# Self attention of a decoder layer: per-head maxima in a ring of three banks, a fourth score bank, and another row order in the stack transfers

**Trace summary.** How to read it: one execution, slowest core, us unless ns; L and a number is a source line. 1 busy time by engine, 2 the same in 40 slices (tenths; PEclk the granted TensorE clock), 3 DMA queues, 4 the chain that set the end, 5 groups by cost and what they waited for, 6 DMA issues and landing times.

```text
span 970.0 us, 15336 instructions
## 1 busy us (share of the span) xinstructions
PE 844.4 (87%) x5182; PEld 525.0 (54%) x5183; DVE 533.2 (55%) x852; ACT 480.5 (50%) x1223; POOL 307.4 (32%) x734
## 2 busy tenths in 40 slices
PE   4939898888888877779999999998789969999996
PEld 2615443333333332354557565574667857888885
DVE  5506757777776740073555646555244656666662
ACT  1321146666666665325663644643124536666672
POOL 6250032233133223078553544544000600000057
PEclk9979959999999996789999999998989989999998
DMA  7424311111111000280000000000000283588234
GB/s 221 175 65 136 129 41 39 38 59 49 48 41 58 11 2 1 101 301 1 2 1 1 1 1 1 1 1 1 0 1 1 99 321 114 194 293 288 73 104 152
DMA packets 47010, 76.75 MB, mean 79 GB/s; under 512 B 5280, under 2 KB 35040, under 8 KB 45408
## 3 DMA queue, kind: packets, MB, share of 16 engines
q1 hardware_dynamic: 31200, 54.79, 17.2%
q10 hardware_dynamic: 14208, 16.92, 5.1%
q0 software_dynamic: 1536, 4.20, 1.3%
HBM read 52.95 MB, written 22.68 MB: 78 GB/s over the span
## 4 chain that ended last, share of the span: by engine, by line
PE 64%; DMA 9%; DVE 8%; ACT 8%; POOL 5%; issue 4%; SPq 2%; ACTq 0%; DVEq 0%; POOLq 0%
PE ps L947 56%; DMA kst<-qk_parts 7%; ACT probs L754 4%; PE ps L1198 3%; DVE nmax L1484 3%; POOL xn_all L659 2%; ACT px L807 1%; PE ps L954 1%; POOL expert_rows_in L650 1%; SPq L426 1%; POOL x_all L666 1%; PE ps L1038 1%; PE ps L1369 1%; DVE nmx L1552 1%; DVE stats L1413 1%
## 5 line engine op out<-in xcount | busy, mean ns | idle before, releaser
L1484 DVE TENSOR_REDUCE nmax<-ps 128x2 f32<-128x1024 f32 (+1 forms) x192 | 180.2, 957 | 99.0 <-PE ps L947 96.2
L754 ACT ACTIVATE probs<-ps 128x512 f32<-128x512 f32 (+3 forms) x384 | 167.8, 489 | 116.3 <-PE ps L947 111.2
L589 POOL TENSOR_SCALAR_AFFINE_SELECT probs<-probs 128x128 f32<-128x128 f32 x256 | 73.2, 294 | 244.7 <-ACT probs L754 239.8
L807 ACT ACTIVATE px<-ps,nmx 128x154 f32<-128x154 f32 x256 | 96.2, 388 | 94.5 <-DVE nmx L1552 94.5
L630 POOL TENSOR_SCALAR px<-px,rsx 128x128 f32<-128x128 f32 x256 | 91.4, 378 | 112.6 <-DVE rsx L1568 112.4
L947 PE MATMUL ps<-qst,kst 50*128 50x512 f32 (+3 forms) x384 | 91.9, 476 | 38.6 <-ACT probs L754 37.2
L947 PEld LDWEIGHTS ps<-qst,kst 50*128 50x128 f32 x384 | 38.6, 198 | 139.8 <-ACT probs L754 111.3
L1743 DVE TENSOR_TENSOR wgu_l<-wgu,wgu_h 128x2048 fp32r<-128x2048 f32 x31 | 71.1, 2293 | 63.0 <-ACT wgu_h L871 63.0
L947 PE MATMUL ps<-probs,vp 128*32 128x512 f32 (+3 forms) x768 | 95.7, 576 | 0.0
L947 PE MATMUL ps<-kst,qst 48*128 48x512 f32 (+3 forms) x384 | 72.0, 376 | 19.3 <-DMA kst<-qk_parts 16.3
L871 ACT CAST wgu_h<-wgu 128x2048 fp32r x31 | 59.1, 1906 | 28.4 <-issue 23.4
(11 more groups left out here) (206 smaller groups left out, 1479.2 us busy)
## 6 DMA issues: line engine op xcount, KB each, us to landing
wgu<-wgu_dram SPq DMA_DIRECT2D x16, 1024.0 KB, 5.7
qk_parts<-qp ACTq DMA_DIRECT2D x16, 512.0 KB, 4.0
wdn<-wdn_dram SPq DMA_DIRECT2D x16, 512.0 KB, 6.8
qst<-qk_parts SPq DMA_DIRECT2D x16, 256.0 KB
kst<-qk_parts SPq DMA_DIRECT2D x16, 256.0 KB
expert_rows_in<-zeros SPq DMA_DIRECT2D x31, 128.0 KB, 3.2
expert_rows_out<-yo ACTq DMA_DIRECT2D x31, 128.0 KB, 1.8
xg<-expert_rows_in ACTq DMA_DIRECT2D x27, 128.0 KB, 2.2
```

Source lines behind the costliest of these rows:

```text
L589: pool.affine_select(out=t, in_=t, compare_op=ALU.is_ge, fill=0.0, base=0, pattern=[[1, P]], channel_multiplier=-1).then_inc(cut_ready, 1)
L754: act.activation(probs[:, v % P_SLOTS, 0:n], ps[:, 4 + v % S_SLOTS, 0:n], ACT.Exp, scale=SELF_SCALE).then_inc(p_ready, 1)
L807: ins = act.activation(px[:, s, i, 0:SK], ps[:, bank + i % 2, i // 2 * SK:i // 2 * SK + SK], ACT.Exp, bias=nmx[:, s, i:i + 1], accum_out=s ...
L1484: dve.tensor_reduce(dst, ps[:, slot:slot + 2, 0:n], AX.X, ALU.max, negate=True).then_inc(m_taken, 1)
```

**Old kernel.**

| What | Before |
|---|---|
| Median of three runs | 977.38 us |
| Profiled execution, own time | 971.77 us |
| Its span in the trace | 970.0 us |
| TensorE busy | 844.4 us (87%) |
| VectorE busy | 533.2 us (55%) |
| ScalarE busy | 480.5 us (50%) |
| GpSimd busy | 307.4 us (32%) |
| Mean granted TensorE clock | 0.932 |

**Task.**

```python
def _L0_attn_ref(x, Wq, bq, Wk, bk, Wv, bv, Wo, bo):
    ...
    q = q.reshape(B, T, NH, HS).transpose(0, 2, 1, 3)   # k and v alike
    scale = 1.0 / np.sqrt(HS).astype(np.float32)
    att = jnp.einsum('bhqd,bhkd->bhqk', q, k) * scale
    causal = jnp.tril(jnp.ones((T, T), dtype=bool))
    att = jnp.where(causal[None, None], att, jnp.float32(-jnp.inf))
    att = jax.nn.softmax(att, axis=-1)
    y = jnp.einsum('bhqk,bhkd->bhqd', att, v)
    y = y.transpose(0, 2, 1, 3).reshape(B, T, C)
    return y @ Wo + bo
x = x + _L0_attn_ref(_layernorm(x, axis=-1), ...)
x = x + _L0_xattn_ref(_layernorm(x, axis=-1), ctx_768, ...)
x = x + _L0_ffn_ref(_layernorm(x, axis=-1), ...)
```

**Patch.** PSUM is divided anew. Scores get four banks (4 to 7) in place of three. The values' products go to bank 3. Banks 0 to 2 form a ring for maxima, turns and outputs: a half takes two banks of the ring, one for each head, and VectorE reduces each head with an instruction of its own, where one instruction had taken both. A turn or an output takes one bank. TensorE waits until as many uses are taken as its next banks need. In the stack transfers the source's dimensions are ordered rows, copies, elements (16 x 2 x 2048 where there are two copies) in place of copies, rows, elements; the order of the rows in the stacks changes with it, in queries and keys alike. Waits for the end of this work count uses; they are left out below.

```diff
...
 WORK_FIRST = [("max", 0, i) for i in range(NHALF)] + [("turn", 0, 0)]
 WORK_EARLY = [w for step in range(-AHEAD, 0) for w in slot_work(step) if w[0] == "max"]
 WORK_ALL = WORK_FIRST + WORK_EARLY + [w for step in range(NG * NST) for w in slot_work(step)] + [("out", NG - 1, 1)]
-SLOT_NO = {w: n for n, w in enumerate(WORK_ALL)}
-assert len(SLOT_NO) == len(WORK_ALL)
+
+
+M_BANKS = 3
+USES = [1 + (w[0] == "max") for w in WORK_ALL]
+USE_NO = {w: sum(USES[:n]) for n, w in enumerate(WORK_ALL)}
+USES_ALL = sum(USES)
+assert len(USE_NO) == len(WORK_ALL)
+O_BANK = 3
 
 GS = 3
-P_SLOTS, S_SLOTS = 8, 3
+P_SLOTS, S_SLOTS = 8, 4
 
 
 XH, XD = 16, 64
...
                             src = parts_d[part:part + 1, qk].to_broadcast((n, B, C, S))
                         else:
                             src = parts_d[part:part + n, qk]
-                        src = src[:, b].rearrange("x (g a d h) t -> g a x d (h t)", a=2, d=HD, h=HPAIR)[g % GH]
+                        src = src[:, b].rearrange("x (g a d h) t -> g a d x (h t)", a=2, d=HD, h=HPAIR)[g % GH]
                         for a in range(2):
                             sp.dma_start(st[s][HALF * a + HD * j:HALF * a + HD * (j + n), :, :].rearrange("p h t -> p (h t)").bitcast(F32), src[a]).then_inc(q_in[s], 16)
 
...
             def copy_output(g, qc):
 
                 act.wait_ge(pv_done, g * NST + (CB, NST)[qc])
-                act.copy(osb[:, qc, :], ps[:, 7, :]).then_inc(o_copied, 1)
+                act.copy(osb[:, qc, :], ps[:, O_BANK, :]).then_inc(o_copied, 1)
 
             for c in range(NCH):
                 act.wait_ge(hi_out[c], 32)
...
                         pe.wait_ge(v_taken, S // CT + 2 * (c - 1 - S // CT) + what + 1)
                     queries_keys(c, what, 4 + (2 + what) % 4)
 
-            def next_slot(work):
-
-                n = SLOT_NO[work]
-                if n >= 2:
-                    pe.wait_ge(m_taken, n - 1)
-                return 2 * (n % 2)
+            def next_banks(work, count):
+
+                n = USE_NO[work]
+                if n + count > M_BANKS:
+                    pe.wait_ge(m_taken, n + count - M_BANKS)
+                return [(n + a) % M_BANKS for a in range(count)]
 
             def max_half(g, i):
                 hp, qb, k0, n = HALVES[i]
                 s = g % GS
                 if i == 0:
                     pe.wait_ge(q_in[s], (g // GS + 1) * 16 * STACK_DMAS)
-                slot = next_slot(("max", g, i))
+                banks = next_banks(("max", g, i), 2)
                 diagonal = k0 + n == (qb + 1) * P
                 for a in range(2):
                     rows = slice(HALF * a, HALF * a + SROWS)
-                    ins = mm(ps[:, slot + a, 0:n], qst[s][rows, hp, qb * P:(qb + 1) * P], kst[s][rows, hp, k0:k0 + n], True, not diagonal)
+                    ins = mm(ps[:, banks[a], 0:n], qst[s][rows, hp, qb * P:(qb + 1) * P], kst[s][rows, hp, k0:k0 + n], True, not diagonal)
+                    if not diagonal:
+                        ins.then_inc(m_ready, 1)
                 if diagonal:
                     for r in range(2):
                         for a in range(2):
                             rows = slice(HALF * a, HALF * (a + 1))
-                            ins = mm(ps[:, slot + a, n - P:n], eye[rows, r, :], maskq[rows, r, :], False, r == 1)
-                ins.then_inc(m_ready, 1)
+                            ins = mm(ps[:, banks[a], n - P:n], eye[rows, r, :], maskq[rows, r, :], False, r == 1)
+                            if r == 1:
+                                ins.then_inc(m_ready, 1)
 
             def turn_max(g):
 
-                slot = next_slot(("turn", g, 0))
+                bank, = next_banks(("turn", g, 0), 1)
                 pe.wait_ge(nm_ready, g + 1)
-                pe.transpose(ps[:, slot, 0:P], nmax[:, g % 2, :], ident[:]).then_inc(m_ready, 1)
+                pe.transpose(ps[:, bank, 0:P], nmax[:, g % 2, :], ident[:]).then_inc(m_ready, 1)
 
             def turn_output(g, qc):
 
-                slot = next_slot(("out", g, qc))
+                bank, = next_banks(("out", g, qc), 1)
                 pe.wait_ge(o_copied, 2 * g + qc + 1)
                 for k in range(CB):
-                    ins = pe.transpose(ps[:, slot, k * P:(k + 1) * P], osb[:, qc, k * P:(k + 1) * P], ident[:])
+                    ins = pe.transpose(ps[:, bank, k * P:(k + 1) * P], osb[:, qc, k * P:(k + 1) * P], ident[:])
                 ins.then_inc(m_ready, 1)
 
             def scores(g, k, hp):
...
                 if k < NDIAG:
                     pe.wait_ge(cut_ready, g * (NDIAG * GH) + (k * GH + GH))
                 for h in range(GH):
-                    ins = mm(ps[VW * h:VW * h + VW, 7, q0 - qc * CT:CT], vp[s][:, kb, h, :], probs[:, (step * GH + h) % P_SLOTS, 0:n],
+                    ins = mm(ps[VW * h:VW * h + VW, O_BANK, q0 - qc * CT:CT], vp[s][:, kb, h, :], probs[:, (step * GH + h) % P_SLOTS, 0:n],
                              k in (0, CB), k in (CB - 1, NST - 1))
                 ins.then_inc(pv_done, 1)
 
...
 
             def take_half(g, i):
                 hp, qb, k0, n = HALVES[i]
-                used = SLOT_NO[("max", g, i)]
-                slot = 2 * (used % 2)
-                if k0 == 0:
-                    dst = nmax[:, g % 2, 0:NU].rearrange("p (a c) -> p a c", a=2)[:, :, hp * QB + qb]
-                else:
-                    dst = nmax2[:, g % 2, :].rearrange("p (a c) -> p a c", a=2)[:, :, hp * CB + qb - CB]
-                dve.wait_ge(m_ready, used + 1)
-                dve.tensor_reduce(dst, ps[:, slot:slot + 2, 0:n], AX.X, ALU.max, negate=True).then_inc(m_taken, 1)
+                for a in range(2):
+                    used = USE_NO[("max", g, i)] + a
+                    if k0 == 0:
+                        at = a * (NU // 2) + hp * QB + qb
+                        dst = nmax[:, g % 2, at:at + 1]
+                    else:
+                        at = a * (NU // 4) + hp * CB + qb - CB
+                        dst = nmax2[:, g % 2, at:at + 1]
+                    dve.wait_ge(m_ready, used + 1)
+                    dve.tensor_reduce(dst, ps[:, used % M_BANKS, 0:n], AX.X, ALU.max, negate=True).then_inc(m_taken, 1)
                 if i == NHALF - 1:
                     dve.wait_ge(m_taken, used + 1)
                     low = nmax[:, g % 2, 0:NU].rearrange("p (c b) -> p c b", b=QB)[:, :, CB:QB]
...
 
             def split_max(g):
 
-                used = SLOT_NO[("turn", g, 0)]
+                used = USE_NO[("turn", g, 0)]
                 dve.wait_ge(m_ready, used + 1)
-                t = ps[0:NU, 2 * (used % 2), 0:P]
+                t = ps[0:NU, used % M_BANKS, 0:P]
                 do(dve.tensor_copy(nmp[:, 0, :], t))
                 dve.tensor_tensor(nmp[:, 1, :], t, nmp[:, 0, :].bitcast(F32), ALU.subtract).then_inc(m_taken, 1)
                 dve.wait_ge(m_taken, used + 1)
...
 
             def take_output(g, qc):
 
-                used = SLOT_NO[("out", g, qc)]
+                used = USE_NO[("out", g, qc)]
                 dve.wait_ge(m_ready, used + 1)
-                o = ps[:, 2 * (used % 2), :].rearrange("p (k h w) -> p k h w", k=CB, h=GH)
+                o = ps[:, used % M_BANKS, :].rearrange("p (k h w) -> p k h w", k=CB, h=GH)
                 do(dve.reciprocal(rsum[:, qc], o[:, :, :, HD:HD + 1]))
                 dst = y_tok[:, qc * CB:(qc + 1) * CB, g * (GH * HD):(g + 1) * (GH * HD)].rearrange("p k (h d) -> p k h d", h=GH)
                 dve.tensor_tensor(dst, o[:, :, :, 0:HD], rsum[:, qc].to_broadcast((P, CB, GH, HD)), ALU.mult).then_inc(m_taken, 1)
...
```

More of the change, by code:

```diff
@@ L460, in _ @@
             sp.wait_ge(o_copied, 2 * NG)
-            sp.wait_ge(m_taken, len(WORK_ALL))
+            sp.wait_ge(m_taken, USES_ALL)
             sp.dma_start(wqx_s[:], rows(wqx)).then_inc(in_cross, 16)
@@ L775, in _ @@
                     exps(g + 1, 1)
-            act.wait_ge(m_taken, len(WORK_ALL))
+            act.wait_ge(m_taken, USES_ALL)
             def copy_normed(c):
@@ L1134, in _ @@
             pe.wait_ge(in_rest, 64)
-            pe.wait_ge(m_taken, len(WORK_ALL))
+            pe.wait_ge(m_taken, USES_ALL)
             pe.wait_ge(p_ready, NG * NST * GH)
```

**Estimate beforehand.** Bounds: TensorE idle for group 0's stacks before the first maxima, then TensorE setting the steps' pace, waiting for the exponential. 977 - 14 - 25 + 4 + 5 = 947 us, a little off for the clock: 944 us, range 922 to 962 us.

**Outcome.** Run time went up by 0.69%.

The kernel after takes 986.63 us (median of 19 runs, 983.22 to 990.49) against 979.2 us before (19 runs; the 977.38 us further up is the median of the first three); the ratio is 1.0069 with a 95% interval of 1.0049 to 1.0088. It is slower by some 0.7%, where 944 us had been forecast. Ratios are taken over fast runs alone, since some runs of the same kernel are over 1.5% slower than its fastest, so they are not the quotients of the medians shown.

What follows compares the result with a forecast made beforehand.

Steps and rivals of the forecast that it cites:

- Transfers, 14 us off the start: Ahead of the first maxima: group 0's stack transfers spread over all engines, load 7.7 us, about 14 us off the path.
- Exponential wait, 25 us of 37.2 to go: In the 96 steps: a fourth score bank removes about 25 us of TensorE's 37.2 us wait, part in the last group.
- I estimate 5 us of new waits in the steps: In the steps: the ring lets TensorE run only half a pair ahead, adding 5 us of new waits.
- VectorE, 30 us more work: 24 halves of 8 groups: two reductions of about 690 ns replace one of 1224 ns, 30 us more VectorE work.
- the other side's way to 1012 us: Steps: VectorE limits, 30 us on path, 19 us ring waits, no exponential wait recovered; chance of over 2% slower 0.04.
- Maxima of group 0, 4 us on the path: Group 0's maxima, made while VectorE is busiest: the added reduction work puts 4 us on the path.
- The clock, "a little off": Clock, at 0.50 in the starting wait, need not climb back: a little off the sum, 947 to 944 us.

**Why the prediction was wrong.**

The main cause of the outcome: in the groups with maxima a new wait, for the ring, took the place of the old wait for the exponential (in the whole attention 37.2 us for the exponential before; after, 37.8 us for the ring and 3.8 us for the exponential), and in its pattern TensorE's granted clock stood at 0.50 for about 10 us in every such group, where it had for about 3 us. A group grew from 34.0 to 37.6 us, and the maxima of the first group and its steps took some 18 us more; this ate what the transfers and the last group gained. That the wait comes from the three banks and from where the two halves of a step's maxima stand, and not from the amount of work, is shown by two runs: with four banks in the ring and the same reductions the kernel took 959.29 us, and with the second scores moved ahead of the first half and the value products between the halves, ring and reductions unchanged, 943.17 us in place of 986.63.

Point by point:

- **Transfers, 14 us off the start: right.** The first reduction starts 12.3 us sooner (74.26 to 61.92 us), and the DMA share of the first group's stacks went from 0.12 to 1.02. The load was put at 7.7 us; from its first issue (47.97 us) to its last landing (59.15 us) it took 11.2 us. (The 22 us given for the load of before were too few as well: 1.57 MB at 51 to 54 GB/s is some 30 us, and that load ran from 46.7 to 73.5 us.) With the row order changed alone the kernel took 961.05 us, 2.1% less than before, and no step grew. The Trainium skill, "DMA: Bandwidth & Descriptors", section "Rules for kernel authors", states that an outermost dimension of few copies confines a transfer to at most as many engines; the shares of this trace agree, 0.12 to 0.13 with two copies outermost and 0.96 to 1.02 with sixteen rows.
- **Exponential wait, 25 us of 37.2 to go: it went, and more, but its time was gained in the last group alone.** In steps with maxima the next wait stood right behind it. With three score banks and the ring of three the exponential wait is 33.8 us and the ring wait 2.5: each hides the other. What was gained was the last group, which has no maxima: 37.25 to 22.69 us. Its wait fell by only 3.6 us; its clock rose from 0.59 to 1.00, which the forecast had not counted on, so the size of this gain is in the main luck.
- **"I estimate 5 us of new waits in the steps": the step that failed.** It measured 37.8 us. The forecast had said that the ring lets TensorE run only half a pair ahead, and then gave it 5 us with no working; the only number beside it was VectorE's idle time, an average over the stretch. What counts is the distance on TensorE between the two halves of a step: some 0.5 us of scores against a reduction of 0.69 us that starts only when the first half is done, about 0.5 us of waiting each time (37.8 us in 74 waits). With four banks in the ring and still one reduction per head, the ring waits vanished from the list and the kernel took 959.29 us.
- **VectorE, 30 us more work: half of it.** The reductions are busy for 195.4 us in place of 180.2, 15.2 us more, since two that follow each other overlap: 1.29 us for two of 512, where one of 1024 had taken 1.22 us. VectorE did not become the limit, so the other side's way to 1012 us is not what happened; but two of its parts were, a wait for the ring (19 us there, 37.8 us measured) and no time gained from the exponential in the steps.
- **Maxima of group 0, 4 us on the path: too little.** From the first reduction to the first exponential it took 46.7 us before and 56.5 us after. With the row order alone it took 47.7 us, and with four banks in the ring and one reduction per head 49.7 us, so about 2 us come with the reductions, and 6.9 us with the ring, which had not been counted here.
- **The clock, "a little off": the other way.** The wait at the start indeed no longer drops it as long, but the steps do. From 200 to 340 us its mean is 0.88 after, and 0.95 before and with the row order alone. With the second scores made twice, in the place of the wait, the kernel fell to 970.11 us; full groups whose clock stayed at 1.00 took 34.6 us, one at 0.86 took 37.84 us. Of the 3.6 us that a group lost, about 1.6 are the clock's and about 2 the short ring's at equal clock: at 1.00 a group takes 34.4 us with three banks in the ring and 32.3 us with four, three score banks in both. The Trainium skill, "TensorE: Matmul & The Clock Gate", section "A second HAM failure mode: psum-queue depth-cycling", tells of a kernel that cycles through PSUM banks and whose small gaps between groups of matmuls make the clock go back and forth between its two levels; this trace agrees, at 1.00 and 0.50 by turns in each group with maxima.

The account, between the profiled executions with the row order alone (959.0 us) and after (986.4 us): 9.0 us up to the first exponential, 8.0 us in the first group up to its second copy, 20.4 us in the next six intervals, less 14.5 us in the last, and 4.5 us behind the first `yT`, the first copy of the next stage. The last term isn't the attention's own: that stretch, unchanged in all kernels, lasts 564.4 to 566.0 us at a mean clock of 0.964 to 0.965 in five of the profiled executions, and 569.5 us at 0.959 in the two others (after, and the other order in a step). So its clock was lower there; why, nothing here shows.

Three things stay open. Why the clock stood at 0.50 from 118 to 158 us in the kernel after wasn't settled: the repeated scores left it so, the other order in the step did not (0.85 in the same window). The clock's part and the wait's part were separated in the groups only, not there. And the other order in a step was not tried with the banks of before, so its 43 us are not all shown to be the ring's.

**What to carry to other kernels.**

When a buffer is taken from one ring to lengthen another, look at the producer's own order: count what it does between filling a slot and needing the one that this frees, and compare it with the consumer's latency in that one step, not with its mean idle time. Two waits of an engine that lie one behind the other need not add up; ending the first can show the second, so ask which wait is next before booking the gain. Where a ring is short, move independent work between its uses: here moving two calls within a step was worth 43 us. And when the cost of a wait is split from the cost of the clock, compare stretches at the same clock: the groups of before were not at full clock either.

**What the runs showed that was not expected.**

- More work made the kernel faster: matmuls repeated in the place of waits took it from 986.63 to 970.11 us. In that kernel a full group took 34.6 us at a granted clock of 1.00 and 37.84 us at 0.86, and the kernel without the added work took 37.6 us at 0.86.
- A little more waiting in the steps had a large price: from 200 to 340 us TensorE waited 18.2 us for the exponential before and 22.4 us for the ring after, and the mean clock was 0.95 and 0.88.
- In the last group the same 148 matmuls took 37.25 us at a mean clock of 0.59 and 22.69 us at 1.00, though the waits in it differ by 3.6 us only.
- Two reductions of 512 from PSUM in a row took 1.29 us, only 0.07 us more than one of 1024 (1.22 us), though each alone is shown with 0.69 us:

```profile
235.34 1.29 DVE L1495 TENSOR_REDUCE nmax<-ps 128x1 f32<-128x512 f32 x2 [0.26 <-PE ps L953]
```
